# The recurrence of a delta-rule scan on 64x64 quarters of TensorE's array, with all read-outs summed there

## What was changed

All products of the scan are issued as pairs on 64x64 quarters of the array (`quarters`), straight (rows 0 to 63 to columns 0 to 63, rows 64 to 127 to columns 64 to 127) for z, kept and read-outs, crossed for x. For that k and v come from a buffer of their own, loaded with the two halves of the partitions exchanged. VectorE does in every step and half the same three operations: product with a, sum u, product with r. All eight read-outs of a group are summed by TensorE. The add of z waits for a signal that x has landed, and x, where there is a kept state, for one that kept has landed. The order on TensorE is: z of half 1 of the step before, x of half 0, read-out sums, z of half 0, x of half 1, read-out sums.

```diff
-A_, B_, K_, V_, W_, R_ = range(NC6)
+A_, B_, W_, R_, K_, V_ = range(NC6)
...
-                        sp.dma_start(coef_d[bass.ds(b, 1), :, t * P:(t + 1) * P].rearrange("o q t f -> t (o q) f"),
-                                     coef[:, s, t].rearrange("p q n g -> p q (n g)")).then_inc(stored[s], 16)
+                        for dst, part in ((coef_d, slice(0, NC4)), (kv_d, slice(NC4, NC6))):
+                            sp.dma_start(dst[bass.ds(b, 1), :, t * P:(t + 1) * P].rearrange("o q t f -> t (o q) f"),
+                                         coef[:, s, t, :, part].rearrange("p q n g -> p q (n g)")).then_inc(stored[s], 16)
...
+                    for half in range(2):
+                        there, here = slice((1 - half) * HP, (2 - half) * HP), slice(half * HP, (half + 1) * HP)
+                        sp.dma_start(kv[here, s * TB * NKV:(s + 1) * TB * NKV].rearrange("p (t n) g -> p t (n g)", t=TB),
+                                     kv_v[there, bass.ds(row, TB)]).then_inc(ld[s], 16)
...
                                 dve.wait_ge(s_ok[h], t)
-                                if summed:
-                                    dve.tensor_tensor(wide(prod[:, h, 1]), wide(state[h][:]), by_j(coef[:, slot(r, A_)]),
-                                                      ALU.mult).then_inc(a_ok[h], 1)
-                                    dve.wait_ge(a_ok[h], at(dve, i * TB + r // 2))
-                                    red(ou[:, U_AT, :, h], prod[:, h, 1].rearrange("p (h i j) -> p h i j", h=HQ, j=D)).then_inc(u_ok[h], 1)
-                                    read(before, h).then_inc(prod_ok[h], 1)
-                                else:
-                                    two = coef[:, slot(before, R_):slot(r, A_) + 1].rearrange("p n g -> p (n g)")
-                                    dve.tensor_tensor(prod[:, h], state[h][:].unsqueeze(1).broadcast_to([P, 2, W]),
-                                                      by_j(two, 2 * HQ), ALU.mult).then_inc(prod_ok[h], 1)
-                                    dve.wait_ge(prod_ok[h], t)
-                                    red(ou[:, before:U_AT + 1:U_AT - before, :, h],
-                                        prod[:, h].rearrange("p k (g j) -> p k g j", j=D)).then_inc(u_ok[h], 1)
+                                dve.tensor_tensor(wide(prod[:, h]), wide(state[h][:]), by_j(coef[:, slot(r, A_)]),
+                                                  ALU.mult).then_inc(a_ok[h], 1)
+                                dve.wait_ge(a_ok[h], t)
+                                dve.tensor_reduce(u[:, :, h], prod[:, h].rearrange("p (h i j) -> p h i j", h=HQ, j=D),
+                                                  AX.X, ALU.add).then_inc(u_ok[h], 1)
+                                read((r - 1) % RING, h).then_inc(prod_ok[h], 1)
...
-                def add(h, src, start=False, weights=ident):
-                    return pe.matmul(state[h][:], weights[:], src, start=start, stop=True, skip_group_check=True)
+                def quarters(dst, src, weights, crossed, start=False, stop=True):
+
+                    for to in range(2):
+                        row = 1 - to if crossed else to
+                        rows = slice(row * HP, (row + 1) * HP)
+                        last = pe.matmul(dst[to * HP:(to + 1) * HP], weights[rows, row * HP:(row + 1) * HP], src[rows],
+                                         start=start, stop=stop, skip_group_check=True)
+                    return last
...
-                        last = pe.matmul(o_p[s][:, 0:TB // 2 * G], ident[:], r_prod[:, s, j].rearrange("p n f g -> p (n f g)"),
-                                         start=j == 0, stop=j == D - 1)
+                        last = quarters(o_p[s], r_prod[:, s, j].rearrange("p n f g -> p (n f g)"), ident, False, j == 0, j == D - 1)
...
+                def add_z(h, t):
+                    pe.wait_ge(z_ok[h], t)
+                    pe.wait_ge(x_in[h], t)
+                    pe.sem_inc(passed, 1)
+                    quarters(state[h], z[:, h], nident, False).then_inc(s_ok[h], 1)
+
+                def add_x(h, t, i, s, k):
+                    pe.wait_ge(prod_ok[h], t)
+                    if k == 0:
+                        pe.wait_ge(kept_ok[h], at(pe, i * 2 + s))
+                        pe.sem_inc(passed, 1)
+                        quarters(state[h], kept[:, h], ident, False, True).then_inc(kept_in[h], 1)
+                        pe.wait_ge(kept_in[h], at(pe, i * 2 + s))
+                    pe.wait_ge(x_ok[h], t)
+                    pe.sem_inc(passed, 1)
+                    quarters(state[h], x[:, k % 2, h], ident, True).then_inc(x_in[h], 1)
...
-                            for h in range(2):
-                                pe.wait_ge(prod_ok[h], t)
-                                if k == 0:
-                                    pe.wait_ge(kept_ok[h], at(pe, i * 2 + s))
-                                    add(h, kept[:, h], True)
-                                pe.wait_ge(x_ok[h], t)
-                                add(h, x[:, r % 2, h])
-                                pe.wait_ge(z_ok[h], t)
-                                add(h, z[:, h], weights=nident).then_inc(s_ok[h], 1)
-                                if PART[k] and not (first and s == 0):
-                                    sum_r(1 - s, PART[k][h])
+                                pe.sem_inc(passed, 1)
+                            sums = PART[k] if not (first and s == 0) else []
+                            if not (first and r == 1):
+                                add_z(1, at(pe, i * RING + r - 1))
+                            add_x(0, t, i, s, k)
+                            if sums:
+                                sum_r(1 - s, sums[0])
+                            add_z(0, t)
+                            add_x(1, t, i, s, k)
+                            if sums:
+                                sum_r(1 - s, sums[1])
```

More of the change, by code:

```diff
@@ L31 @@
 NC6 = 6
-A_, B_, K_, V_, W_, R_ = range(NC6)
+A_, B_, W_, R_, K_, V_ = range(NC6)
+NC4 = 4
 RL = 64
@@ L52, in dram @@
             return nc.dram_tensor(name, shape, F32, kind="Internal").ap()
-        coef_d = dram("coef_d", (B, Q, T, NC6 * G))
+        coef_d = dram("coef_d", (B, Q, T, NC4 * G))
+        kv_d = dram("kv_d", (B, Q, T, (NC6 - NC4) * G))
         bg_d = dram("bg_d", (B * T, 2 * C))
@@ L73, in decoder_kernel @@
         mark = nc.snapshot_sems()
-        project(nc, d, ident, coef_d, bg_d)
+        project(nc, d, ident, coef_d, kv_d, bg_d)
         reuse_semaphores(nc, mark)
-        scan(nc, d, ident, nident, coef_d, o_d, w13, s_w13)
+        scan(nc, d, ident, nident, coef_d, kv_d, o_d, w13, s_w13)
         w2 = sb("w2", [P, NE * (MD // P), C])
@@ L117, in _, with project @@
             sp.wait_ge(s_spare, 16)
-def project(nc, d, ident, coef_d, bg_d):
+def project(nc, d, ident, coef_d, kv_d, bg_d):
     ctx = ExitStack()
@@ L402, in rows @@
                     if cur:
-                        act.wait_ge(stored[s], (i + 1) * 32)
+                        act.wait_ge(stored[s], (i + 1) * 64)
                         wait(act, rr_ok, (b - 1) * TT)
@@ L477, in _ @@
                 for s in range(2):
-                    for done in (stored[s], g_st[s], bonus_st[s]):
+                    sp.wait_ge(stored[s], 64 * (B // 2 + 1))
+                    for done in (g_st[s], bonus_st[s]):
                         sp.wait_ge(done, 32 * (B // 2 + 1))
@@ L485, in _ @@
                 for s in range(2):
-                    dve.sem_inc(stored[s], 32)
+                    dve.sem_inc(stored[s], 64)
                     dve.sem_inc(g_st[s], 32)
@@ L578, in rows @@
                     if prev:
-                        dve.wait_ge(stored[1 - s], (i + s) * 32)
+                        dve.wait_ge(stored[1 - s], (i + s) * 64)
                         unit_keys(b - 1, 1 - s)
@@ L679, in _, with scan @@
                 batches(pool, rows)
-def scan(nc, d, ident, nident, coef_d, o_d, w13, s_w13):
+def scan(nc, d, ident, nident, coef_d, kv_d, o_d, w13, s_w13):
     ctx = ExitStack()
@@ L700, in scan @@
         RING = 2 * TB
-        coef = sb("sc_coef", [P, RING * NC6, G])
+        HP = P // 2
+        NKV = NC6 - NC4
+        coef = sb("sc_coef", [P, RING * NC4, G])
+        kv = sb("sc_kv", [P, RING * NKV, G])
         x = sb("sc_x", [P, 2, 2, W])
@@ L704, in scan @@
         kept = sb("sc_kept", [P, 2, W])
[L705 to L708, removed]
+        prod = sb("sc_prod", [P, 2, W])
+        r_prod = sb("sc_r_prod", [P, 2, D, TB, 2, GH])
+        u = sb("sc_u", [P, HQ, 2, IH])
+        o = sb("sc_o", [P, 2, TB, HQ, 2, IH])
         state = [ctx.enter_context(nc.psum_tensor(f"sc_state{i}", [P, W], F32)) for i in range(2)]
-        o_p = [ctx.enter_context(nc.psum_tensor(f"sc_o_p{i}", [P, 512], F32)) for i in range(2)]
+        o_p = [ctx.enter_context(nc.psum_tensor(f"sc_o_p{i}", [P, TB * G], F32)) for i in range(2)]
         ld, stored = both("ld"), both("stored")
```

(59 more changed lines are left out.)

## The computation

```
def step(S, xs):
    r_t, w_t, k_t, v_t, a_t, b_t = xs
    sa = jnp.einsum('bhij,bhj->bhi', S, a_t)
    S = S * jnp.exp(w_t)[:, :, None, :] + sa[..., None] * b_t[:, :, None, :] + v_t[..., None] * k_t[:, :, None, :]
    o_t = jnp.einsum('bhij,bhj->bhi', S, r_t)
    return (S, o_t)
_, o = jax.lax.scan(step, S0, xs)
```

## Where the time went without the edit

| | before |
|---|---|
| median of 3 runs | 3422.92 us |
| profiled execution, its own time | 3421.83 us |
| its span | 3420.3 us |
| granted TensorE clock, mean | 0.974 |
| PE busy | 3139.9 us (92%) |
| DVE busy | 2486.1 us (73%) |
| POOL busy | 1948.1 us (57%) |
| ACT busy | 970.8 us (28%) |
| POOL z and x of the scan, one | 1055 ns each |

### One profiled run, no edit

How to read it: one execution, slowest core, us unless ns; L and a number is a source line. 1 busy time by engine, 2 the same in 40 slices (tenths; PEclk the granted TensorE clock), 3 DMA queues, 4 the chain that set the end, 5 groups by cost and what they waited for, 6 DMA issues and landing times. The chain is left out here.

```text
span 3420.3 us, 48961 instructions
## 1 busy us (share of the span) xinstructions
PE 3139.9 (92%) x13398; PEld 1891.3 (55%) x13399; DVE 2486.1 (73%) x4326; ACT 970.8 (28%) x2134; POOL 1948.1 (57%) x1967
## 2 busy tenths in 40 slices
PE   7999969999999999999949999999959999999992
PEld 6888834444444444444426666666636666666661
DVE  5888879999999999999938999999843223223226
ACT  5888830000000000000016666565521111111111
POOL 4566678888888888888834555555532222222220
PEclk9999989999999999999969999999979999999996
DMA  4555431111111111111032333333322223223236
GB/s 120 172 175 184 166 137 59 58 49 49 49 54 71 49 49 49 51 68 49 31 114 76 107 107 95 101 104 113 98 90 43 45 45 46 45 45 46 45 46 204
DMA packets 248174, 282.59 MB, mean 83 GB/s; under 512 B 71488, under 2 KB 225600, under 8 KB 244032
## 3 DMA queue, kind: packets, MB, share of 16 engines
q1 hardware_dynamic: 200640, 222.12, 20.6%
q0 software_dynamic: 25728, 34.75, 6.0%
q10 hardware_dynamic: 21760, 25.17, 2.2%
HBM read 153.64 MB, written 128.33 MB: 82 GB/s over the span
## 5 line engine op out<-in xcount | busy, mean ns | idle before, releaser
L790 POOL TENSOR_TENSOR sc_z<-sc_ou,sc_coef 128x512 f32<-128x512 f32 x510 | 538.1, 1055 | 187.7 <-DVE sc_ou L806 187.7
L856 PE MATMUL sc_state<-sc_z,nident 128*128 128x512 f32 x1020 | 544.5, 615 | 41.1 <-POOL sc_z L790 40.5
L1785 POOL DMA_INDIRECT x_d<-e_y,e_to x136 | 212.0, 1559 | 597.2 <-ACT e_y L1766 575.4
L769 POOL TENSOR_TENSOR sc_x<-sc_coef 128x512 f32<-128x512 f32 x512 | 540.1, 1055 | 9.9 <-DMA sc_coef<-coef_d 9.9
L856 PE MATMUL sc_state<-sc_x,ident 128*128 128x512 f32 x1024 | 525.0, 595 | 18.8 <-POOL sc_x L769 18.5
L806 DVE TENSOR_REDUCE sc_ou<-sc_prod 128x64 f32<-128x1024 f32 x510 | 486.7, 954 | 17.5
L1800 DVE COPY e_h_t<-e_ht_p 128x512 f32<-128x512 f32 x136 | 94.0, 691 | 418.4 <-PE e_ht_p L1731 418.4
L856 PEld LDWEIGHTS sc_state<-sc_z,nident 128*128 128x128 f32 x1020 | 174.1, 188 | 359.4 <-POOL sc_z L790 291.0
L907 ACT COPY sc_ou<-sc_o_p 128x128 f32<-128x128 f32 x64 | 13.9, 269 | 1258.7 <-PE sc_o_p L861 1258.7
L839 DVE TENSOR_TENSOR sc_prod<-sc_state,sc_coef 128x1024 f32<-128x1024 f32 x256 | 312.7, 1221 | 48.9 <-DMA o_d<-sc_ou 16.7
L861 PEld LDWEIGHTS sc_o_p<-sc_r_prod,ident 128*128 128x128 f32 x1024 | 194.5, 190 | 212.4 <-issue 208.4
(11 more groups left out here) (246 smaller groups left out, 5479.0 us busy)
## 6 DMA issues: line engine op xcount, KB each, us to landing
coef_d<-coef SPq DMA_DIRECT2D x64, 768.0 KB, 4.4
sc_coef<-coef_d SPq DMA_DIRECT2D x32, 1536.0 KB, 6.1
e_x<-xs_d SPq DMA_DIRECT2D x136, 128.0 KB, 2.0
bg_in<-bg_d SPq DMA_DIRECT2D x32, 512.0 KB, 3.9
m_send_row<-x_d SPq DMA_DIRECT2D x64, 256.0 KB, 3.1
x_in<-in_x_dram SPq DMA_DIRECT2D x32, 256.0 KB, 5.2
bg_d<-gate SPq DMA_DIRECT2D x64, 128.0 KB, 1.7
bg_d<-bonus SPq DMA_DIRECT2D x64, 128.0 KB, 3.9
```

What stands on the lines that cost most here:

```text
L769: ins = pool.tensor_tensor(wide(x[:, r % 2, h]), by_i(coef[:, slot(r, V_)].rearrange("p (h f i) -> p h f i", h=HQ, f=2)[:, :, h]), by_j(co ...
L790: pool.tensor_tensor(wide(z[:, h]), by_i(ou[:, U_AT, :, h]), by_j(coef[:, slot(r, B_)]), ALU.mult).then_inc(z_ok[h], 1)
L856: return pe.matmul(state[h][:], weights[:], src, start=start, stop=True, skip_group_check=True)
L1785: pool.indirect_dma_start(x2_d, bass.IndirectOffsetOnAxis(to[:, m, 0:1], 0), y[:, s], None, compute_op=ALU.add).then_inc(added, 16)
```

## On the chip

The edit cost 0.96% of the run time.

The changed kernel takes 3457.99 us (median of 4 runs, 3453.74 to 3459.90) beside 3421.96 us for the kernel before: a ratio of 1.0096, 95% interval 1.0083 to 1.0110. It is 36 us slower; 3395 us was forecast. Its profiled span is 3455.6 us, against 3420.3.

What follows compares the result with a forecast made beforehand. VectorE bounds the scan before the change, a chain through state h after it, 4.75 us a step for 4.86. 28 us saved over 255 steps, some 7 us back in the last sum, projection unmoved: 3395 us, between 3335 and 3460.

Steps and rivals of the forecast that it cites:

- 28 us saved: Scan: a step falls from 4.86 to 4.75 us, 0.11 us less over 255 steps.
- 7 us back: After the scan: the last sum of read-outs doubles in width and costs some 7 us.
- upper end, 3460 us: Whole kernel: slowest time of the forecast range, 3335 to 3460 us around 3395 us.
- the one way to a slower kernel that it named: Scan: crossed and straight quarters do not overlap, TensorE carries 5.4 us a step, about 3555 us; slower overall had chance 0.27.
- VectorE as the pace of the scan: Scan before the change: VectorE sets the pace, busy 9.3 of 9.7 us per two steps with the kept product.
- The chain as the new limit: Scan: product, sum, read product, x, wait, z limit the step at 2.06 + 1.12 + 1.12 + about 0.1 = 4.4 us.
- The sum over eight steps: Scan: 35.2 + 1.8 for the kept step + 1.0 for two double-sum steps = 38.0 us, 4.75 a step.
- The projection should not move: Projection, ahead of the scan: no change in time expected.
- The last sums: Read-out sums after the scan: doubled in width, some 7 us more.
- The quarters side by side: TensorE in the scan: quarters run at once; two half-array products of 480 columns took 1.07 us together.

## Review

### Why the prediction was wrong

**The main cause.** The change frees VectorE, which the forecast took for the engine that sets the pace, but puts two TensorE products of one half in series, with a wait between them until the first has landed, and that chain takes a little longer than a group of eight steps took before. VectorE's busy share in the scan fell from 92% to 82%, and its wait for the state rose from 35 to 169 us in 1000; a group takes 39.39 us after 39.01. What the waits cost was shown in a kernel with 14 of the 16 read-out sums left out: with x on the straight quarters too, so that no wait is needed, a group fell from 38.17 to 35.99 us. With the waits nothing was gained where the gain was to come from, and two prices beside it stayed: the store of the projection, split in two (with one transfer again, and nothing else changed, 14.4 us of the 36 were gone), and the doubled last sums, 6.8 us.

The forecast's own terms don't add up either: 28 us saved and 7 us back from 3422.92 us are 3402 us, not 3395. And its upper end, 3460 us, lies above the 3457.99 measured by luck, since none of its terms leads there: the one way to a slower kernel that it named, quarters that don't overlap, isn't what happened.

**VectorE as the pace of the scan: neither as full as stated nor alone.** The forecast had it busy for 9.3 of 9.7 us, from durations that overlap: an operation of 0.68 us is followed by the next after 0.60 (1319.37 and 1319.97 in VectorE's timeline below). By its busy time VectorE was at 92% before the change, 369.03 of 400 us, and TensorE stood beside it at 388.01. Which of the two held the scan back before was not shown by any run.

**The chain as the new limit: right, and its undisturbed step too.** The forecast put a step at 4.4 us by product, sum, read product, x, wait, z. The trace has 4.45. TensorE's timeline of the changed kernel shows it (start, duration, passes):

```profile
1303.12 0.65 PE L863 MATMUL sc_state<-sc_x,ident 64*64 64x512 f32 x2 [0.28 <-DVE sc_r_prod L825]
1303.13 0.65 PE L863 MATMUL sc_o_p<-sc_r_prod,ident 64*64 64x512 f32 x2
...
1304.30 1.07 PE L863 MATMUL sc_state<-sc_z,nident 64*64 64x512 f32 x4
```

x starts at 1303.12 and z at 1304.30: 1.18 us, against 0.86 between products that follow each other on the same quarters without a wait, as in the kernel with all sums and x on the straight quarters (3581.13 us). With 14 of the 16 sums left out the step stayed at 4.45 us; with x put on the straight quarters there and the waits gone, it fell to 4.13.

**The sum over eight steps: too low, and this step failed first.** The forecast added 1.8 us for the kept step and 0.5 us for each of two steps with double sums to eight steps of 4.4 us, 38.0 us in all; the trace has 39.4. One part is the base, eight times 0.05 us. The kept step is as forecast, 1.8 us above the others (6.28 us, 1317.44 to 1323.72). The two steps with double sums cost 0.65 and 0.55 us (1302.89 to 1307.99 to 1312.99), not 0.5 each. The part left out altogether is the second half of the kept step. VectorE's timeline of the changed kernel, and TensorE's at that place:

```profile
1302.89 0.68 DVE L841 TENSOR_TENSOR sc_prod<-sc_state,sc_coef 128x512 f32<-128x512 f32 x1
...
1307.99 0.69 DVE L841 TENSOR_TENSOR sc_prod<-sc_state,sc_coef 128x512 f32<-128x512 f32 x1 [0.56 <-PE sc_state L863]
...
1312.99 0.69 DVE L841 TENSOR_TENSOR sc_prod<-sc_state,sc_coef 128x512 f32<-128x512 f32 x1 [1.08 <-PE sc_state L863]
...
1317.44 0.69 DVE L841 TENSOR_TENSOR sc_prod<-sc_state,sc_coef 128x512 f32<-128x512 f32 x1 [0.52 <-PE sc_state L863]
...
1319.37 0.68 DVE L848 TENSOR_TENSOR sc_kept<-sc_state,sc_coef 128x512 f32<-128x512 f32 x1
1319.97 0.68 DVE L841 TENSOR_TENSOR sc_prod<-sc_state,sc_coef 128x512 f32<-128x512 f32 x1
...
1323.72 0.69 DVE L841 TENSOR_TENSOR sc_prod<-sc_state,sc_coef 128x512 f32<-128x512 f32 x1 [1.15 <-PE sc_state L863]
...
1326.98 0.69 DVE L841 TENSOR_TENSOR sc_prod<-sc_state,sc_coef 128x512 f32<-128x512 f32 x1 [1.25 <-PE sc_state L863]
...
1328.91 0.68 DVE L841 TENSOR_TENSOR sc_prod<-sc_state,sc_coef 128x512 f32<-128x512 f32 x1
```

```profile
1322.60 1.08 PE L863 MATMUL sc_state<-sc_z,nident 64*64 64x512 f32 x4
1323.48 1.05 PE L863 MATMUL sc_state<-sc_kept,ident 64*64 64x512 f32 x4
```

Half 0 goes on at 1323.72, but half 1, whose product with a began at 1319.97, only at 1326.98, 7.0 us later: its kept, x and z must go through TensorE one behind the other, and its kept comes behind z of half 0 on the straight quarters (1322.60, then 1323.48). VectorE, which takes the halves in turn, then starts half 0 at 1328.91, 5.19 us after 1323.72, where 4.45 is the rule. That 0.74 us a group remained when 14 of 16 sums were left out, so it is not the sums; the timeline points to the queue of the two halves, which no run took away by itself. 0.4, 0.74 and 0.2 us are the 1.4 us between 38.0 and 39.4, and in place of the 28 us that the forecast had saved, 11 us were lost over the 30 groups.

**The projection should not move: wrong.** The forecast put this at nothing, and named no price for the store that the change splits in two. The store is on the path there: ScalarE waits for it before it writes the next key, 2.15 us a batch before and 2.70 after, and TensorE, without a gap there until then, now has gaps (300.00 of 300 us busy, then 296.25). The transfers of the changed kernel (KB each, median us to landing):

```profile
coef_d<-coef SPq DMA_DIRECT2D x64, 512.0 KB, 3.5
...
kv_d<-coef SPq DMA_DIRECT2D x64, 256.0 KB, 4.0
```

Together they move what one transfer of 768 KB moved, in shorter runs. With one store again a batch took 13.41 us in place of 13.83 (loads of every second batch 26.81 and 27.67 us apart), and the first kept product of the scan came 13.9 us earlier, of the 17.3 lost ahead of it. The other 3.4 us go with a longer wait of GpSimd for the scan's first load, 13.20 us after 9.91, which one store left at 13.35. Whether the number of transfers or the length of their runs costs it wasn't separated.

**The last sums: right.** Some 7 us were forecast, from 7.14 to 13.95 us was measured.

**The quarters side by side: right.** In the rows above, x on the crossed quarters and a sum on the straight ones start 0.01 us apart, and neither is longer for it: z follows x by 1.18 us (1303.12 to 1304.30), and by the same 1.18 us where 14 of the 16 sums were left out and none ran beside x (1304.95 to 1306.13). The Trainium skill says so too (TensorEngine Tiling (Array Packing), Key Properties: tiles operate independently); the trace agrees. The same page of the Trainium skill, in Gotcha 1, says that different row tiles cannot access one PSUM bank at the same time; z's two quarters, of different rows and different partitions of one bank, took 1.07 us together in the row at 1304.30, where the full array had taken 1.12 for the same z, so for them the measurement decides otherwise. The way to the slower side that the forecast named, TensorE full at 5.4 us a step, is what the kernel with x on the straight quarters ran into: 43.4 us a group, 3581 us, TensorE busy for 397.82 of 400 us. The crossing is needed for this plan; the wait is its price.

### What to carry to other kernels

Taking work from the busiest engine pays only down to the next limit, so add up the chain of one round, wait by wait, and add it for every half and for the odd rounds too: here the chain was 39.4 us a group where VectorE's work had become about 32 (82% of it). Add up the other engines as well: with the waits gone a step took 4.13 us, and GpSimd's two z and two x alone take 4.06, so little more was to be had there. Splitting an accumulation over parts of the array that must wait for each other trades bandwidth for latency, 0.32 us a step here, and is worth it only where the engine is short of throughput. A store that a later stage wants in two pieces can cost in the stage that writes it: look for the engine that waits for its buffer.

### What the runs showed of the hardware

A product of 512 columns on a pair of 64x64 quarters takes as long as on the full array, 1.02 to 1.08 us to its end (1.02 to 1.13 on the full array) and 0.86 us to the next, so here the quarters could gain only through overlap with the other pair. And 768 KB stored in two transfers instead of one cost the projection 0.42 us a batch, while the DMA engines' share stayed at 0.52 to 0.53.
